# Attention in a fused two-layer block: key loads in pairs, the query high parts on ScalarE, and one wide sum matmul

### What does this kernel compute?

```python
x = x + masked_linear(layernorm(x))            # L0 attn
x = x + silu_ffn_q4(layernorm(x))              # L0 ffn
# L1 attn: the stretch that the change touches (1024 tokens, 32 heads of 16, 8 key groups)
q = bitnet_linear(h, q_weight, q_scale)        # y * (s * scale), then nan_to_num
k = bitnet_linear(h, k_weight, k_scale); v = bitnet_linear(h, v_weight, v_scale)
scores = einsum('bhqd,bhkd->bhqk', q, k) / sqrt(16)
out = einsum('bhqk,bhkd->bhqd', softmax(scores), v)
x = x + bitnet_linear(out, o_weight, o_scale)  # s = mean |o_weight| per row
x = x + routed_sign_linear(layernorm(x))       # L1 ffn
```

### What does the change do?

`keys` now loads two groups per call, so calls for odd groups go. The last two groups (0 and 1) are loaded together after the queries of U = 1, where they were loaded singly after `collect` in U = 2 and 3; groups 6 and 7 go together before U = 1. The tile CS is zeroed and loaded two units earlier. The high part of each later query tile (QP[:, 0]) is written by ScalarE, for q = 2 to 7 after step 6 of the odd units 1 to 11, and no more by GpSimd. Before the first unit, the first column scores are issued two row steps later, and the column sums of RAWO are one matmul of 512 columns at n = 20 in place of four of 128 at n = 16 to 19.

```diff
             def keys(g):
-                sp.wait_ge(sem("ks_loaded"), (g + (KVH if g < 2 else 0)) * KS_SEM - 2 * KS_SEM)
-                load_group(KS[:, g], g, "ks_loaded")
+                sp.wait_ge(sem("ks_loaded"), (g or KVH) * KS_SEM - 2 * KS_SEM)
+                for g in (g, g + 1):
+                    load_group(KS[:, g], g, "ks_loaded")
...
             keys(4)
-            keys(5)
             ahead(0, 0)
             queries(0, 1, 0)
             keys(6)
             for U in range(1, UNITS - 3):
                 collect(U - 1, (U - 1) % 2, (U - 1) // 2, ((U - 1) // 2 + 1) % 2)
-                if U < 4:
-                    keys((U + 6) % KVH)
                 if U % 2 == 0:
                     publish(U // 2 - 1, U // 2 % 2)
                 ahead(U, U % RING)
                 if U % 2 == 0:
                     fetch(U // 2 - 1, U // 2 % 2)
                 queries(U, (U + 1) // 2 + 1, U % RING)
-                if U == 6:
+                if U == 1:
+                    keys(0)
+                if U == 4:
                     sp.wait_ge(sem("cs_zero"), 1)
...
# GpSimd, next_q
-                pool.wait_ge(sem("qs_loaded"), i * (2 * QS_SEM))
-                pool.wait_ge(sem("finite_done"), i * 2 + len(EARLY))
-                pool.sem_inc(sem("qp_free"), 1)
-                pool.tensor_copy(QP[:, 0], YC[:]).then_inc(sem("part_hi"), 1)
                 rest(i + (len(EARLY) - 1), YC[:], [QP[:, e] for e in range(2)])
...
             two_units(1)
-            two_units(2)
...
             pool.memset(CS[:], 0.0).then_inc(sem("cs_zero"), 1)
-            with pool.Fori(3, PAIRS - 1) as i:
+            with pool.Fori(2, PAIRS - 1) as i:
                 two_units(i)
# ScalarE, ahead of maxima(0, 0)
+            act.wait_ge(sem("qs_loaded"), 2 * QS_SEM)
+            act.wait_ge(sem("finite_done"), len(EARLY) + 2)
+            high_part(YC[:], QP[:, 0])
# ScalarE, attend, at the end of each step s; q = U // 2 + 2 for odd U < UNITS - 3, else None
+                    if s == 6 and q is not None:
+
+                        act.wait_ge(sem("qs_loaded"), q * (2 * QS_SEM))
+                        act.wait_ge(sem("finite_done"), q * 2 + len(EARLY))
+                        high_part(YC[:], QP[:, 0])
# TensorE, ahead of attend(0)
-                if n == MAXT + AHEAD - 3:
+                if n == MAXT + AHEAD - 1:
                     pe.wait_ge(sem("mt_done"), 1)
                     pe.wait_ge(sem("ks_ones"), 16 * LANES * 3)
                     for j in range(REP):
                         score_cols(0, 0, j)
...
-                if MAXT <= n < MAXT + KT:
-                    k = n - MAXT
+                if n == MAXT + 4:
                     pe.wait_ge(sem("abso_done"), 4)
-                    ins = pe.matmul(PS[:, 6, P * k:P * k + P], ONES[:], RAWO[:, 0, P * k:P * k + P], start=True, stop=True)
-                    if k == KT - 1:
-                        ins.then_inc(sem("abso_sums"), 1)
+                    pe.matmul(PS[:, 6], ONES[:], RAWO[:, 0], start=True, stop=True).then_inc(sem("abso_sums"), 1)
```

### What did one profiled run look like?

One profiled execution on the slowest core, in us unless ns is written; L12 is line 12 of the kernel. 1 busy time (PEld: TensorE's weight loads), 2 busy tenths in 40 slices (PEclk: granted clock), 3 DMA queues, 4 the chain that ended last, 5 costly groups with the idle time before them and its releaser, 6 DMA issues.

```text
span 705.2 us, 12024 instructions
## 1 busy us (share of the span) xinstructions
PE 664.9 (94%) x4412; PEld 388.7 (55%) x4412; DVE 575.4 (82%) x775; ACT 392.8 (56%) x729; POOL 210.5 (30%) x212
## 2 busy tenths in 40 slices
PE   2896999999999998999999999999999999997997
PEld 1685888787888886443333333333333333343775
DVE  6899787616876787967999999999999999683785
ACT  2342332202332135137888888889888888766352
POOL 2534233102320125310404132050413212063496
PEclk9999999999999999558999999999999999999989
DMA  8711634202200035211122121201212110000011
GB/s 291 186 31 54 169 105 111 85 1 74 76 1 0 1 99 146 72 46 28 51 56 70 32 48 29 50 10 34 47 33 48 31 43 10 10 26 9 1 45 76
DMA packets 24366, 41.13 MB, mean 58 GB/s; under 512 B 8160, under 2 KB 9504, under 8 KB 23800
## 3 DMA queue, kind: packets, MB, share of 16 engines
q1 hardware_dynamic: 24312, 40.40, 21.1%
HBM read 25.42 MB, written 2.22 MB: 39 GB/s over the span
## 4 chain that ended last, share of the span: by engine, by line
PE 70%; DVE 14%; issue 7%; ACT 4%; POOL 4%; DMA 1%; POOLq 0%; DVEq 0%; ACTq 0%
PE PS L1595 22%; PE PS L1610 20%; PE PS L1445 6%; PE PS L1446 5%; PE PS L1447 5%; PE PS L1576 3%; PE PS L1552 3%; DVE sb_XN L1031 2%; ACT sb_PR L910 2%; PE PS L1623 2%; DVE sb_N L1076 1%; DVE sb_HF L1129 1%; DVE sb_UU L1123 1%; ACT sb_HH L785 1%; PE PS L1545 1%
## 5 line engine op out<-in xcount | busy, mean ns | idle before, releaser
L1209 DVE TENSOR_REDUCE sb_MX<-PS 128x1 f32<-128x1024 f32 x256 | 305.0, 1221 | 23.1 <-PE PS L1576 20.5
L910 ACT ACTIVATE sb_PR<-PS 128x512 f32<-128x512 f32 x512 | 275.7, 599 | 57.5 <-PE PS L1595 38.2
L1576 PE MATMUL PS<-sb_KS,sb_QS 48*128 48x512 f32 x448 | 167.4, 448 | 0.0
L1610 PE MATMUL PS<-sb_PR,sb_VS 128*32 128x256 f32 (+1 forms) x1856 | 161.1, 419 | 0.1
L1595 PE MATMUL PS<-sb_QS,sb_KS 50*128 50x512 f32 x448 | 156.9, 444 | 1.1 <-ACT sb_PR L910 0.7
L1595 PEld LDWEIGHTS PS<-sb_QS,sb_KS 50*128 50x128 f32 x448 | 65.7, 184 | 88.9 <-ACT sb_PR L910 67.7
L1610 PEld LDWEIGHTS PS<-sb_PR,sb_VS 128*32 128x32 f32 x1856 | 36.7, 108 | 78.8 <-issue 52.1
L1445 PE MATMUL PS<-sb_XNH,sb_WH 128*128 128x512 f32 x176 | 69.6, 396 | 2.5 <-DVE sb_XNL L1041 1.6
L1576 PEld LDWEIGHTS PS<-sb_KS,sb_QS 48*128 48x128 f32 x448 | 67.5, 184 | 3.3 <-DVE sb_MX L1209 3.0
L1447 PE MATMUL PS<-sb_XNH,sb_WL 128*128 128x512 f32 x176 | 69.2, 393 | 0.0
L1446 PE MATMUL PS<-sb_XNL,sb_WH 128*128 128x512 f32 x176 | 69.0, 392 | 0.0
(11 more groups left out here) (197 smaller groups left out, 1005.0 us busy)
## 6 DMA issues: line engine op xcount, KB each, us to landing
sb_QS<-sb_QP SPq DMA_DIRECT2D x96, 64.0 KB, 2.2
sb_P<-in_p SPq DMA_DIRECT2D x22, 256.0 KB, 2.8
sb_S<-in_s SPq DMA_DIRECT2D x22, 256.0 KB, 4.0
sb_KS<-sb_KP SPq DMA_DIRECT2D x48, 64.0 KB, 2.5
sb_S<-in_s SPq DMA_DIRECT2D x44, 64.0 KB, 2.4
sb_X<-in_x SPq DMA_DIRECT2D x4, 512.0 KB, 9.0
out<-sb_ZO SPq DMA_DIRECT2D x8, 256.0 KB, 2.0
sb_NUM<-sb_OT SPq DMA_DIRECT2D x60, 32.0 KB
```

Of the source, the lines that this page charges most:

```text
L910: act.activation(PR[:, s % 2, j], PS[:, key_bank(key_turn(U, s, j))], ACT.Exp, scale=float(HD) ** -0.5).then_inc(sem("exp_done"), 1)
L1209: dve.tensor_reduce(MX[:, par, i % LANES, i // LANES:i // LANES + 1], PS[:, b:b + 2], mybir.AxisListType.XY, ALU.max).then_inc(sem("max_do ...
L1576: ins = pe.matmul(PS[:, b + c], QS[at:at + SROWS, slot, j, P * qt:P * qt + P], keys(n // MAXT if isinstance(n, int) else None, g)[at:at + ...
L1610: ins = pe.matmul(PS[at:at + 32, 6, qs], VS[:, par, s], PR[:, s % 2, j, qs], start=(s == 0 and b == 0), stop=(s == TT - 1 and b == blocks ...
```

### How fast was the old version?

| | |
|---|---|
| median time | 709.93 us |
| profiled execution | 707.06 us, span 705.2 us |
| PE, DVE, ACT, POOL busy | 94%, 82%, 56%, 30% |
| 290 to 320 us: granted TensorE clock | 0.50 |
| 320 to 330 us: granted TensorE clock | 0.84 |
| 400 to 500 us: PE, DVE, ACT, POOL busy | 99.87, 97.13, 88.67, 23.70 us |
| one row maximum (L1209) | 1221 ns, 256 of them |
| one exponential (L910) | 599 ns, 512 of them |

### What did the forecast say?

The prediction took VectorE's row maxima to bound attention from 335 us on. Its terms summed as 709.9 - 1.5 (start-up) + 2.4 (DC wait) + 1.0 (ScalarE) = 711.8 us; it forecast 711.5 us, range 707.5 to 716.

### What happened to the run time?

Change in run time: +0.56%.

The changed kernel takes 712.24 us (median of 20 runs, 704.15 to 719.26); the kernel before, run beside it, 706.24 us (20 runs, 703.63 to 711.45). The ratio is 1.0056, with a 95% interval of 1.0032 to 1.0081: about 4.0 us slower (0.0056 x 706.24). The ratio is of the fast runs alone, without three slow ones of the 20 (715.65, 716.08 and 719.26 us), and the two medians lie 6.0 us apart. The profiled execution of after took 716.15 us, span 714.4 us, which is 9.2 us over the profiled span of before, so it shows the loss larger than the typical run has it.

A forecast was written before the change was run, and what follows sets the result against it.

The forecast's parts named there:

- DC would be issued near 367 us and land near 369: In SyncE's queue, twelve key loads go ahead of collect(1), so DC is issued near 367 us instead of 359.26.
- this wait, 2.4 us forecast: At VectorE's reciprocal of DC, at 366.69 us amid its maxima: a single wait of some 2.4 us.
- a stall could bring the clock down: In U=2, a stall could drop the clock again, costing more than all terms together; called short, given no size.
- 1.0 us for ScalarE: In six pairs, the high part delays TensorE 0.4 us each; VectorE sees 0.15 us of each, about 1 us.
- 1.5 us off for the start-up: At start-up, one 512-column matmul of about 2 us replaces four taking 2.9 us, and a 0.30 us wait goes.
- a denser start would let the clock rise sooner: At start-up, the clock, 0.5 until about 322 us, rises some microseconds sooner; part of a faster case near 706.5 us.
- VectorE busy 97 of 100 us with row maxima: In attention from 335 us on, VectorE sets the pace, so what it waits for is lost almost in full.

### Why was the prediction right in its direction and missed in its sum?

The forecast was 711.5 us in a range of 707.5 to 716, 1.6 us more than the 709.9 us of before; its terms, as written, add up to 1.9. The changed kernel took 712.24 us (median of 20 runs), inside the range. That it came within 0.7 us is partly luck. The 709.9 us were the median of three runs, and 20 runs of the kernel before gave 706.24, so the base was 3.7 us too high, and this hid a loss that was forecast too small: 4.0 us by the ratio (1.0056, 1.0032 to 1.0081), two and a half times the 1.6, and 6.0 us by the medians. Slower by over half a per cent had been given a chance of 0.27, within half a per cent 0.56.

The main cause of the outcome is the place of twelve key transfers in SyncE's queue. They stand ahead of the transfers that collect unit 1 (one unit is a sixteenth of attention), so VectorE, which sets the pace, waits 2.70 us for the denominators DC of the softmax. TensorE stands still for 2.23 us behind it, and its granted clock falls from 1.00 to 0.50 until it returns inside 382 to 384 us. In the profiles the two units that hold this took 48.61 us instead of 40.80. Moving the same transfers one place, behind the collection, gave 705.19 us and a ratio of 0.9986 (0.9960 to 1.0012); the key loads changed alone in the kernel before gave 1.0147 (1.0086 to 1.0208); and with the wait left in and only TensorE's gap filled by ten matmuls whose result nothing reads the ratio was 1.0009 (0.9977 to 1.0040).

- Right: that DC would be issued near 367 us and land near 369 (issued at 367.08, in use at 368.99), that VectorE would wait, and that this wait, 2.4 us forecast and 2.70 measured, would be lost in full. With the clock kept up by the filled gap, the two units took 43.47 us, 2.67 more than in before: just the wait.
- Missed: that a stall could bring the clock down, at a price above all other terms together, was named but left out of the sum because "it is short". This is the step that failed. The clock fell after a gap of 2.23 us, and the stretch behind it cost 5.11 us in the profiled run (7.81 - 2.70), almost twice the wait itself. In the kernel before with the key loads changed alone it cost 6.94 us. The typical loss of the changed kernel, 4.0 us, is smaller than that of its profiled run, 9.2 us. The mean granted clock of that run was 0.945 (716.15 us), and 0.970 in the shortest (704.15 us), so the runs spend unequal times at the low clock; where in the run, and whether the clock falls behind the wait in each of them, no profile shows.
- Missed: 1.0 us for ScalarE, which now writes the high part of the queries. The instruction takes 0.63 us, and ScalarE was back in step before the next unit. With this part alone on ScalarE two units took 40.79 us against 40.80, and the ratio was 1.0006 (0.9974 to 1.0038). The error was to let a delay of an engine that is not the slowest reach VectorE at a rate that was not read from any row. The timeline has ScalarE's next four exponentials without the gaps that stand between them in before, which is probably where the delay went.
- Right as a step, not there in the time: 1.5 us off for the start-up. The one sum matmul took 2.07 us, as forecast, and VectorE needed 13.59 us instead of 14.86 from the minus-maxima near 296 us (the negated row maxima, which VectorE writes once per unit) to the row maximum near 310, a gain of 1.27 us. But the lead that is left at unit 1 goes by when the clock rises: it rose 2 us later than in before in the changed kernel's profile, which kept 0.39 us, and some 4 us sooner than in before in the kernel with ScalarE's part alone, which was 2.08 us ahead with the old start-up. So the forecast's idea that a denser start would let the clock rise sooner isn't borne out, and what moves the rise is open. With ScalarE's part and the start-up changed, and all else as before, the ratio was 0.9997 (0.9972 to 1.0023). The tail, from the last minus-maxima to the end, takes 95.6 to 97.6 us in the five profiles with the changed start-up and 93.8 to 94.9 in the three without; that it takes the gain back is possible and not shown.
- A reading: the forecast had VectorE busy 97 of 100 us with row maxima. The 97.13 us are all of its work, and the maxima are 93.58 of them; that VectorE sets the pace stands all the same.

The Trainium skill, page "TensorE: Matmul & The Clock Gate", section "HAM oscillation — how this bites in real kernels", describes this mechanism: waits for transfers between bursts of matmuls bring the array's clock down, and the next burst begins slow. The trace agrees, with the clock at 0.50 behind TensorE's gap of 2.23 us and at 1.00 where the gap was filled; the wait here is VectorE's for a transfer, and TensorE's for VectorE. The section "What's actually happening" of the same page says that the throttled state is the default and activity releases it; this case agrees in that matmuls whose result nothing reads were enough to hold the clock at 1.00.

The Trainium skill, page "DMA: Bandwidth & Descriptors", section "Issuing engines are not separate DMA queues", holds that issuing from several engines saves only the sequencer's time, usually small beside the transfer. Here this time counted: the twelve key transfers held SyncE's queue for 8.51 us, 0.71 us each, against a median of 2.5 us from the issue of such a transfer to its landing in the profile of before. The DMA share was 0.32 in the stretch from 360 to 364 us, so it was by all signs the issue and not the bandwidth that kept DC back. Issuing from another engine was not tried.

### What carries over to other kernels?

An in-order queue is part of the schedule: before a batch of transfers is moved ahead of another, look for the instruction of the slowest engine that waits for the last transfer behind it, and count the batch at its issue time (0.63 to 0.71 us for each key transfer here). Price a wait on a kernel that keeps TensorE busy as the wait plus the stretch at half clock that can follow it; 2.7 us of waiting became 7.8 in the profile here. And when a part of a change is undone to test it, look for what else was moved because of it: the earlier zeroing of CS waits for the last key load, and undoing the key loads alone took one wait away and brought another (ratio 1.0123, 1.0056 to 1.0190). And take the base of a forecast from as many runs as the answer: three runs put it 3.7 us too high here.

### What did the hardware show that was not expected?

A gap of 2.23 us on a TensorE that had been busy 100% since 340 us was enough for the clock to fall, and the clock then stayed at 0.50 although TensorE was busy 8.00 of the 8 us that followed: until inside 382 to 384 us in the changed kernel, until inside 388 to 392 us in the kernel before with the key loads changed (gap 2.43 us), and it was still 0.50 at 408 to 410 us after the gap of 4.22 us that ended at 390.66, in the kernel with the key loads put back and CS still zeroed early, where VectorE waited 4.7 us for GpSimd. A busy TensorE did not bring the clock back at once in any of the three, so most of the stall's price lay behind the stall in the first two (5.11 of 7.81 and 6.94 of 9.84 us). Ten matmuls of 2.46 us in all, whose result nothing reads, took the way over the two units from 48.61 to 43.47 us, and the ratio from 1.0056 to 1.0009, about 3.3 us (0.0047 x 706). The two ratios' intervals overlap a little; the two profiles differ clearly, one of each kernel.
